# Shifted FFN input kept in PSUM, loops of the first stage laid out, and the norms of two units moved behind the exponentials

**Profile.** One profiled execution on the slowest core, in us unless ns is written; L12 is line 12 of the kernel. 1 busy time (PEld: TensorE's weight loads), 2 busy tenths in 40 slices (PEclk: granted clock), 3 DMA queues, 4 the chain that ended last, 5 costly groups with the idle time before them and its releaser, 6 DMA issues. The chain is left out here.

```text
span 5208.5 us, 133222 instructions
## 1 busy us (share of the span) xinstructions
PE 4746.6 (91%) x46208; PEld 3477.9 (67%) x46208; DVE 4354.3 (84%) x9905; ACT 3552.7 (68%) x11154; POOL 2674.4 (51%) x2522
## 2 busy tenths in 40 slices
PE   7999999997999899999999999999999999999996
PEld 4666666665667676676767667676766767666665
DVE  7888887887888888888888888888888888888886
ACT  3444444446777777777777777777777777777774
POOL 5555555555555555555555555555555555555452
PEclk9999999999999999999999999999999999999997
DMA  1000000002111111111111111111111111111111
GB/s 46 3 3 3 3 3 1 2 3 56 45 40 43 42 53 40 45 45 40 44 49 45 40 44 45 48 45 43 44 42 51 42 43 45 40 49 45 40 43 52
DMA packets 106093, 188.73 MB, mean 36 GB/s; under 512 B 20064, under 2 KB 26976, under 8 KB 105056
## 3 DMA queue, kind: packets, MB, share of 16 engines
q1 hardware_dynamic: 105440, 180.50, 13.1%
HBM read 25.23 MB, written 4.19 MB: 6 GB/s over the span
## 5 line engine op out<-in xcount | busy, mean ns | idle before, releaser
L1057 ACT ACTIVATE pr<-SB,nms,inv 128x96 f32<-128x96 f32 x3072 | 1281.1, 427 | 414.5 <-DVE nms L1229 411.6
L739 POOL TENSOR_TENSOR pr<-pr,rs 128x384 f32<-128x384 f32 x768 | 634.9, 827 | 1718.2 <-DVE rs L1242 1718.2
L723 POOL TENSOR_TENSOR rot<-rot,t 128x512 f32<-128x512 f32 x768 | 1009.4, 1314 | 5.8 <-DVE t L1147 5.8
L1021 ACT ACTIVATE sq<-Q 128x512 f32<-128x512 f32 x768 | 459.3, 598 | 407.8 <-PE Q L791 390.9
L789 PE MATMUL Q<-whi,xs_hi 128*128 128x512 f32 x1152 | 549.3, 477 | 204.9 <-DVE kT L1164 200.1
L1057 ACT ACTIVATION_READ_ACCUMULATOR pr<-SB,nms,inv 128x1 f32 x3072 | 610.7, 199 | 0.0
L1222 DVE TENSOR_REDUCE SB<-SB 128x4 f32<-128x384 f32 x768 | 429.3, 559 | 213.0 <-PE SB L819 211.4
L1145 DVE TENSOR_TENSOR rot<-Q,tab 128x512 f32<-128x512 f32 x768 | 530.9, 691 | 24.5 <-ACT sq L1021 22.7
L833 PE MATMUL OB<-prT,v 96*64 96x64 f32 x12288 | 528.6, 229 | 0.6 <-issue 0.6
L350 PE MATMUL OB<-probsT,vg 128*128 128x512 f32 x1024 | 526.8, 597 | 0.0
L1147 DVE TENSOR_TENSOR t<-Q,tab 128x512 f32<-128x512 f32 x768 | 522.2, 680 | 0.0
(11 more groups left out here) (147 smaller groups left out, 10056.2 us busy)
## 6 DMA issues: line engine op xcount, KB each, us to landing
v<-vt SPq DMA_DIRECT2D x384, 192.0 KB, 2.6
v<-vt SPq DMA_DIRECT2D x384, 128.0 KB, 2.4
v<-vt SPq DMA_DIRECT2D x288, 64.0 KB, 1.9
stage<-in_next SPq DMA_DIRECT2D x47, 224.0 KB, 3.0
v<-vz SPq DMA_DIRECT2D x96, 64.0 KB, 1.9
fw<-in_fw SPq DMA_DIRECT2D x6, 537.0 KB, 4.3
wo<-in_wo SPq DMA_DIRECT2D x6, 512.0 KB, 5.2
x_scratch<-x1s SPq DMA_DIRECT2D x8, 256.0 KB, 2.0
```

The lines of the kernel that those rows point to most:

```text
L723: pool.tensor_tensor(rot[:, c, :], rot[:, c, :], t2[:, c % 2, :], ALU.add).then_inc(S["rot0"], 1)
L739: pool.tensor_tensor(pr[:, k % 2, :, :], pr[:, k % 2, :, :], rs[:, k % 2, :].unsqueeze(2).to_broadcast([P, 4, KEYS]), ALU.mult).then_inc(S ...
L1057: nc.scalar.activation(pr[:, k % 2, unit, :], SH[:, h, j * KEYS:(j + 1) * KEYS], ACT.Exp, bias=nms[:, k % 2, unit:unit + 1], scale=inv[:, ...
```

**Starting point.**

| what | value |
|---|---|
| median of three runs | 5194.15 us (5187.86 to 5210.87) |
| profiled execution, its span | 5210.53 us, 5208.5 us |
| busy: TensorE, VectorE, ScalarE, GpSimd | 91%, 84%, 68%, 51% |
| VectorE's copy of the shifted half out of YB (L1180), ScalarE's copy of the other half (L1066) | 414 ns and 408 ns, once an iteration |
| TensorE's product with the shift matrix (L923), 256 columns, two records each | 431 ns a record |
| TensorE's wait for VectorE's copy of kT before a projection (L789), 1500 to 5000 us | 177.1 us in 213 waits |
| ScalarE's wait for VectorE's nms before the exponentials (L1057), same stretch | 358.8 us in 296 waits |

**Task.**

```python
x = x + layernorm(attn(layernorm(x)))
h = layernorm(x)
for i in range(6):
    h = attn_layer(shift_tokens(h), Wqkv[i], q_scale[i], k_scale[i], Wo[i]) + h  # 16 heads of 64, window 32
    h = ffn_layer(shift_tokens(h), ln_g[i], ln_b[i], W1[i], b1[i], W2[i], b2[i]) + h
x = x + layernorm(h)

# shift_tokens: the second half of the features comes from the token before
# attn_layer:   q and k divided by their norm per head, scaled, rotary; softmax; values; Wo
# ffn_layer:    layernorm of the shifted input, W1 (128 -> 2 x 341), a * gelu(gate), W2
```

**Patch.** The four parts, as they stand in the program:

1. The four loops of engines and the one of the store queue in the first stage are laid out instruction by instruction.
2. For the FFN, TensorE writes both halves of the shifted input into YB, the unshifted one by a product with the identity. The statistics and the normalisation read YB; the two copies into xs go.
3. On ScalarE the `rsqrt` of the even steps moves from before the step's exponentials to behind them, and so does the rounding of the FFN's normalised input (xn_hi) in step 6; on VectorE the reciprocal goes ahead of xn_lo.
4. On TensorE the transposes of the probabilities go ahead of the Wo products in steps with k mod 4 = 2; the lower halves of the layer input are taken out in steps 1 and 2 in place of both in step 2.

```diff
-                    with pe.Fori(1, BATCH - 1) as b:
+                    for b in range(1, BATCH - 1):
                         body(b)
...
# TensorE, second stage
+                        if not (first and k == 0) and not (tail and k > 0):
+                            pe.wait_ge(S["pn"], base + k)
+                            at_least(pe, S["pte"], base + k - 1)
+                            for unit in range(4):
+                                last_mm = pe.transpose(PB[0:KEYS, unit * P:(unit + 1) * P],
+                                                       pr[:, (k + 1) % 2, unit, :], ident[:, :])
+                            last_mm.then_inc(S["pt"], 1)
                         if k % 4 == 2 and not (first and t == 0) and not (tail and t > 0):
...
-                        if not (first and k == 0) and not (tail and k > 0):
-                            pe.wait_ge(S["pn"], base + k)
...
                         if k == 3:
...
-                            pe.matmul(YB[:, 0:256], shift[:, 0, :], X[:, bass.ds(row, TILES), DIM // 2:DIM],
+                            y = YB[:, :].rearrange("p (t c) -> p t c", t=TILES)
+                            pe.matmul(y[:, :, 0:DIM // 2], ident[:, :], X[:, bass.ds(row, TILES), 0:DIM // 2],
+                                      start=True, stop=True)
+                            pe.matmul(y[:, :, DIM // 2:DIM], shift[:, 0, :], X[:, bass.ds(row, TILES), DIM // 2:DIM],
                                       start=True, stop=False)
...
# ScalarE
-                        if k % 2 == 0 and not tail and not (last and k > 12):
-                            rsqrt(n - 1, (k + 3) // 4, (0 if k % 4 == 2 else 1))
...
-                            act.wait_ge(S["xnT"], base)
-                            nc.scalar.copy(xn_p[0][:, :], xnT[:, :]).then_inc(S["xnh"], 16)
...
-                        if k == 3 and not first:
-                            act.wait_ge(S["xr"], base)
-                            xa = X[:, bass.ds(TILES * ((it - 1) % BATCH), TILES), :]
-                            nc.scalar.copy(xs[:, :, 0:DIM // 2], xa[:, :, 0:DIM // 2]).then_inc(S["xf"], 16)
+                        if k % 2 == 0 and not tail and not (last and k > 12):
+                            rsqrt(n - 1, (k + 3) // 4, (0 if k % 4 == 2 else 1))
+                        if k == 6 and not first:
+                            act.wait_ge(S["xnT"], base)
+                            nc.scalar.copy(xn_p[0][:, :], xnT[:, :]).then_inc(S["xnh"], 16)
...
# VectorE
-                    if k == 2 and not ends:
-                        shifted_low(base)
+                    if k in (1, 2) and not ends:
+                        shifted_low(base, k - 1)
...
-                        dve.tensor_copy(xs[:, :, DIM // 2:DIM],
-                                        YB[:, 0:256].rearrange("p (t c) -> p t c", t=TILES)).then_inc(S["xsd"], 16)
-                        dve.wait_ge(S["xsd"], base)
-                        dve.wait_ge(S["xf"], base)
-                        layernorm_stats(dve, lambda j: xs[:, j, :], stats, mv, ln_f[0], ln_f[1], base - 16, 16)
+                        layernorm_stats(dve, lambda j: YB[:, j * DIM:(j + 1) * DIM], stats, mv, ln_f[0], ln_f[1],
+                                        base - 16, 16)
...
-                            dve.tensor_scalar(xs[:, j, :], xs[:, j, :], mv[:, j, 0:1], rstd[:, j:j + 1],
+                            dve.tensor_scalar(xs[:, j, :], YB[:, j * DIM:(j + 1) * DIM], mv[:, j, 0:1], rstd[:, j:j + 1],
                                               ALU.subtract, ALU.mult).then_inc(S["xn"], 4)
```

More of the change, by code:

```diff
@@ L224, in _ @@
                     store(0)
-                    with sp.Fori(1, BATCH) as b:
+                    for b in range(1, BATCH):
                         store(b)
@@ L284, in _ @@
                     body(0, first=True)
-                    with pool.Fori(1, BATCH - 1) as b:
+                    for b in range(1, BATCH - 1):
                         body(b)
@@ L427, in _ @@
                     body(0, first=True)
-                    with act.Fori(1, BATCH - 1) as b:
+                    for b in range(1, BATCH - 1):
                         body(b)
@@ L565, in _ @@
                     body(0, first=True)
-                    with dve.Fori(1, BATCH - 1) as b:
+                    for b in range(1, BATCH - 1):
                         body(b)
@@ L590, in build @@
             "av oev wo xr "
-            "xf sh xsd xn xnt xnT xnh xnl w1h w1l "
+            "sh xn xnt xnT xnh xnl w1h w1l "
             "gate ge act aa u w2 xw "
@@ L922, in body @@
                             row = TILES * ((it - 1) % BATCH)
-                            pe.matmul(YB[:, 0:256], shift[:, 0, :], X[:, bass.ds(row, TILES), DIM // 2:DIM],
+                            y = YB[:, :].rearrange("p (t c) -> p t c", t=TILES)
+                            pe.matmul(y[:, :, 0:DIM // 2], ident[:, :], X[:, bass.ds(row, TILES), 0:DIM // 2],
+                                      start=True, stop=True)
+                            pe.matmul(y[:, :, DIM // 2:DIM], shift[:, 0, :], X[:, bass.ds(row, TILES), DIM // 2:DIM],
                                       start=True, stop=False)
-                            pe.matmul(YB[:, 64:256], shift[:, 1, :], X[:, bass.ds(row, TILES - 1), DIM // 2:DIM],
+                            pe.matmul(y[:, 1:TILES, DIM // 2:DIM], shift[:, 1, :],
+                                      X[:, bass.ds(row, TILES - 1), DIM // 2:DIM],
                                       start=False, stop=True).then_inc(S["sh"], 16)
@@ L928, in body @@
                             pe.wait_ge(S["xn"], base)
-                            pe.wait_ge(S["xsd"], base)
                             for j in range(TILES):
@@ L1103, in _, with shifted_low @@
             def _(dve):
[L1104 to L1110, removed]
+                def shifted_low(base, part):
+                    dve.wait_ge(S["fxa"], base + 24 + 8 * part)
+                    if part == 0:
+                        dve.tensor_tensor(xs0[1][64:P, WINDOW + 1:WINDOW + SEQ], YB[64:P, 0:SEQ - 1],
+                                          xs0[0][64:P, WINDOW + 1:WINDOW + SEQ], ALU.subtract).then_inc(S["xlo"], 8)
+                    else:
+                        dve.tensor_tensor(xs0[1][0:64, WINDOW:WINDOW + SEQ], YB[0:64, :],
+                                          xs0[0][0:64, WINDOW:WINDOW + SEQ], ALU.subtract).then_inc(S["xlo"], 8)
                 def split_high(it):
@@ L1235, in body @@
                             unit_copy(n - 2, ((k + 2) // 4) % TILES, (k + 2) % 4)
+                        if not tail:
+                            dve.wait_ge(S["exp"], 4 * (base + k + 1))
+                            dve.reciprocal(rs[:, k % 2, :], sums_b[:, k % 2, :]).then_inc(S["rec"], 1)
                         if k == 6 and not first:
@@ L1239, in body @@
                                               ALU.subtract).then_inc(S["xnl"], 16)
-                        if not tail:
-                            dve.wait_ge(S["exp"], 4 * (base + k + 1))
-                            dve.reciprocal(rs[:, k % 2, :], sums_b[:, k % 2, :]).then_inc(S["rec"], 1)
                         if k % 4 == 2 and not (first and t == 0) and not (tail and k > 2):
@@ L1283, in _ @@
                 dve.wait_ge(S["ones"], 7)
-                shifted_low(-16)
+                shifted_low(-16, 0)
+                shifted_low(-16, 1)
                 for c in range(4):
```

**Outcome.** The edit cost 2.6% of the run time.

The kernel after takes 5338.6 us (median of four runs), the kernel before, on the same chip, 5202.5 us. The ratio is 1.0261, 95% interval 1.0231 to 1.029: slower by 136 us.

The account below looks back on a forecast made before the run. TensorE was taken to bound the kernel, but not alone: in the second stage it lacks short waits for a chain through VectorE, ScalarE and GpSimd. 30 + 58 - 24 = 64 us less gave 5130 us, 8 in 10 between 5030 and 5250.

Parts of the forecast that it names:

- the step on the norms: Even-step norms behind the exponentials: GpSimd's product comes later; about 2 us an iteration lost, 1.5 gained, 24 us lost.
- First stage: Laying out the loops removes register work and six returns on each engine; 30 us gained.
- The bound: First stage: at most the 56 us that TensorE idles there can come back.
- FFN input: VectorE saves 1.7 us an iteration, TensorE gains a product of about 0.8; 1.2 us net over 48 iterations, 58 us.
- The 1.5 us an iteration that earlier exponentials should give back: Even steps: exponentials start some tenths earlier because the norms no longer precede them; 1.5 us an iteration gained.
- The way to the other side: The 1.3 us wait bites in all four steps with k mod 4 = 1, 250 us lost, giving 5284 us.

**Why the prediction was wrong.**

It forecast 5130 us, faster by 64 us; the kernel became slower by 136 us. The main cause is the step on the norms: with the norms of the even steps moved behind the exponentials and nothing else changed, the kernel before went from 5205.0 to 5353.0 us, and TensorE's waits for the rotated unit from one to 240, 279.9 us in all.

- **First stage, 30 us forecast.** Right in sign, half in size: the second stage began 13.0 us earlier (1186.6 to 1173.6 us). Over all traces it began at 1186.6 and 1192.5 us with the loops and between 1171.9 and 1173.6 us without. The bound, all of TensorE's idle time there, was no measure of what loops cost.
- **FFN input, 58 us forecast.** Right in sign. Its sum took 1.2 us net of a gain of 1.7 us and a new product of 0.8 us and gave no reason for not taking 0.9. With the norms and xn_hi (the rounding of the FFN's normalised input) both back in their old places, the kernel took 5111.6 us, 93 us below the kernel before; 13 us are the first stage's, so some 80 us belong to this part and the two small moves, which were not run apart. The mechanism was only half seen. The 602 ns of a normalisation were the mean of two kinds, 332 to 343 ns in 145 of 192 and 1405 to 1415 ns in the 47 that ran beside a GpSimd operation; out of PSUM all 192 took 396 to 405 ns, not 277 ns. And about half of the gain is the clock: TensorE's idle time of some 1.85 us in step 5 was followed by a clock of 0.50 in 25 of 44 iterations, and with an idle time of 1.13 us there it stayed at 1.00. Iterations at full clock went from 81.60 to 80.74 us, which is 0.86 us; the mean of all iterations before was 82.53 us, so the clock cost 0.93 us an iteration, some 45 us in all. That 80 us lie near 58 us is in part luck, as the prediction has no term for the clock. The sum of (1 - granted clock) x time from 1400 to 5000 us was 70.0 us before and 0.0 us there. The Trainium skill, in "TensorE: Matmul & The Clock Gate", section "Terms", counts the penalty of a throttled clock in that manner, as throttled time times the missing share; that would be an estimate of 1.6 us an iteration here, and the trace shows less, 0.93 us.
- **Norms, 24 us lost forecast.** The chain was foreseen well: a wait of 1.3 us was named, and 1.15 us were measured in the mean, 1.43 us in the step looked at. The step that failed is "it should bite in steps 1 and 5; elsewhere Wo or FFN products keep TensorE busy meanwhile". In a traced iteration it bit in steps 1, 5, 9 and 13, by 1.34, 1.43, 1.16 and 1.43 us, and in step 11 by 0.25 us. The 1.5 us an iteration that earlier exponentials should give back did come: between the two kernels that differ by the norms alone, at 5111.6 and 5211.0 us, steps 4, 6 and 14 became shorter by 1.65 us together. So the term that was mis-sized is the loss, 2 us an iteration forecast and 3.5 us measured, in steps 1, 5, 9, 11 and 13. The way to the other side that the prediction named, the wait in all four steps 1, 5, 9 and 13, is what happened. That its 5284 us lie near the measured time is in part luck: TensorE's waits for kT fell by 140 us in return, and xn_hi, which it left out, cost 128 us.
- **xn_hi, not priced at all.** The prediction took no term for the rounding of the normalised FFN input that went behind the exponentials in step 6. Put back alone, with VectorE's xn_lo ahead of the reciprocal again, it gave 128 us (5338.6 to 5211.0 us). VectorE waited for it in order, at xn_lo; xn_lo and the addition behind it, which has nothing to do with it and frees TensorE's bank, both came late: TensorE waited 2.2 us in each iteration. With the norms early it costs 35 us; behind them, 128 us.

What stays open: how much of the norms' cost is TensorE's wait for GpSimd and how much ScalarE's own lateness. With TensorE's value projection put into the wait, the waits fell from 274.0 to 88.5 us, but the norms' cost only from 99 to 58 us. In steps 5 and 9 the loss went; in step 1 none of it did. There VectorE waited 1.06 us for casts of ScalarE, 53.6 us in the run, that came behind the late norms; with early norms these waits are 3.8 us. The change itself had put VectorE's half of that work into step 1: in the kernel before with the norms alone moved, these waits are 4.0 us.

**What to carry to other kernels.**

When a small operation moves behind a long one on its engine, follow its result through every engine to the busiest one, and ask in which steps that one arrives first; work put ahead of a wait hides it only in steps where nothing else is late as well. Price every operation that moves, and look also at what stands behind the waiting instruction in order. And price a removed idle time twice, by itself and by the clock that goes with it; iterations at full clock, held against the mean, show the second.

**What was not expected of the hardware.**

In a kernel whose TensorE is busy for 91% of its time, single idle times of 1.84 to 2.19 us were followed by 3 to 7 us at half clock in 25 of 44 iterations and by none in the other 19; in another kernel here one of 1.28 us was followed by 3 us at half clock. What decides is not shown. The sum of (1 - granted clock) x time fell from 70.0 us to zero where the idle time in step 5 was 1.13 us.

VectorE's operations between SBUF tiles stretch beside GpSimd. In the kernel before, the normalisation out of SBUF took 332 to 343 ns where it overlapped no GpSimd operation and 1405 to 1415 ns where it did; in the kernel after, out of PSUM, it took 396 to 405 ns, though 188 of 192 overlapped one. xn_lo, with two SBUF inputs, took 678 to 691 ns in its old place, beside no GpSimd operation, and 946 to 1396 ns in the kernel after beside GpSimd's products. The Trainium skill, in "SBUF — State Buffer", section "Who interferes with whom", says that VectorE shares a port pair with GpSimd, that an operation with two SBUF inputs or in a two-port mode contends for it, and one with at most one SBUF input outside these modes does not. The ranges of xn_lo agree; those of the normalisation out of SBUF, with one large SBUF input, agree if it ran in a two-port mode, which no run here shows.
